# Row sums of attention partly on GpSimd, kept weight chunks and more staging in an attention and ternary-FFN kernel

## What was changed

In blocks 0 to 2, ten of the 16 steps no longer send their exponentials through the ones matmul. GpSimd adds the `pt` buffers of these steps into `acc` (nine adds of 128 x 1024 and one of 128 x 512 that folds the halves), and one plain f32 matmul of `acc` with a column of ones joins the sum in the block's last step. The exponential that reuses a buffer waits for the add as well. These blocks take 19 chunks each where they took 21, later blocks more, and three chunks in five of the absolute sums of gate and up are ScalarE's. The last 16 gate and up chunks that are summed are loaded into space that x transposed has left (`keep`), and GpSimd takes them from there, so they are not loaded twice. Four more staging buffers lie in the space of v, in use after attention; all loads are issued by the SyncE queue, where ScalarE issued 21. The loads of x for tiles 1 to 3 wait for one step each instead of the end of attention, and tile 1's is issued ahead of the last weight loads.

```diff
-N_LAST = 162
+SUMB = (0, 1, 2)
+SUMJ = (1, 2, 3, 5, 6, 7, 9, 10, 11, 13)
+N_LAST = 165
...
-        for _c in range(4):
+        for _c in (1, 2, 3):
             CH.append((1, _w, _r, _c))
+for _w in (0, 1):
+    for _r in range(NHC):
+        CH.append((1, _w, _r, 0))
...
-        ON_ACT[_i] = _i % 2 == 1
+        ON_ACT[_i] = _i % 5 in (1, 3, 4) if _w < 2 else _i % 2 == 1
...
+ATT_TWO = [(4, 7, 10)] * 3 + [(1, 4, 7, 10, 13)]
+ATT_TWO += [(1, 3, 5, 7, 9, 11, 13)] * 3 + [range(6)]
...
-        k = 2 if _j in (1, 4, 7, 10, 13) else 1
+        k = 2 if _j in ATT_TWO[_b] else 1
...
+KEPT = range(NGU1 - 16, NGU1)
+MOVED = range(NGU1, NGU1 + 16)
...
     def sp_program(sy):
...
             elif t < 4:
-                sy.wait_ge(sm["av"], 128)
+                sy.wait_ge(sm["av"], 125 + t)
...
         def w_load(i):
+            if i in MOVED:
+                return
+            if i in KEPT:
+                sy.wait_ge(sm["pv"], NQB)
+                sy.dma_start(out=keep[i - KEPT[0]][:], in_=src
+                             ).then_inc(sm["kl%d" % (i - KEPT[0])], 16)
+                return
...
-        while n_ld < N_ATT or PREV[n_ld] < N_ATT:
+        x_load(1)
+        while n_ld < NCH and (PREV[n_ld] is None or PREV[n_ld] < N_ATT):
             w_load(n_ld)
             n_ld += 1
-        for t in (1, 2, 3):
-            x_load(t)
+        x_load(2)
+        x_load(3)
...
     def pool_program(gp):
...
+        def row_sums(b, j):
+            g, n = 16 * b + j, SUMJ.index(j)
+            if n == 0:
+                return
+            gp.wait_ge(sm["pexp"], g + 1)
+            if n > 1:
+                gp.wait_ge(sm["sa"], SA[g] - 1)
+            gp.tensor_tensor(acc[:], acc[:] if n > 1 else pt[:, (g - 1) % 3, :, :].bitcast(F32),
+                             pt[:, g % 3, :, :].bitcast(F32), ALU.add
+                             ).then_inc(sm["sa"], 1)
+            if j == SUMJ[-1]:
+                gp.wait_ge(sm["sa"], SA[g])
+                gp.tensor_tensor(acc[:, 0, :], acc[:, 0, :], acc[:, 1, :], ALU.add
+                                 ).then_inc(sm["sa"], 1)
...
     def dve_program(v):
...
-                for i in FFN_CH.get((t, ob), []):
-                    chunk(i)
...
     def act_program(s):
...
                 if g >= 3:
                     s.wait_ge(sm["av"], g - 2)
+                    if g - 3 in SA:
+                        s.wait_ge(sm["sa"], SA[g - 3])
...
-                    if i in NEXT:
-                        s.wait_ge(sm["wq"], FREE[i][1])
-                        n = NEXT[i]
-                        s.dma_start(out=wst[SLOT[n]][:], in_=rows(wdT, CH[n][2])
-                                    ).then_inc(sm["wl%d" % SLOT[n]], 16)
...
         def attend(g):
...
+            if b in SUMB and j in SUMJ:
+                i.then_inc(sm["av"], 1)
+                return
             for c in range(2):
                 kc = 2 * j + c
+                if b in SUMB and kc == 31:
+                    pe.wait_ge(sm["sa"], SA[b, "end"])
+                    pe.matmul(ps_y[0:1, 1, :], onesf[:, 0:1], acc[:, 0, :],
+                              start=False, stop=False)
                 i = pe.matmul(ps_y[0:1, 1, :], ones_r[:, 0:1], pt[:, g % 3, c, :],
                               start=(kc == 0), stop=(kc == 31))
             i.then_inc(sm["av"], 1)
```

More of the change, by code:

```diff
@@ L34 @@
 NSTM = 176
+NSTX = 4
 NXT = 4
@@ L58 @@
 QUANT = [(0, 0)]
+SUMS = []
 FREE = {}
@@ L62 @@
     if _p == 1:
-        ABS_COL[_i] = _cv + _ca
-        ON_ACT[_i] = _i % 2 == 1
+        ABS_COL[_i] = 32 * _w + (_r if _w == 2 else 4 * _r + _c)
+        ON_ACT[_i] = _i % 5 in (1, 3, 4) if _w < 2 else _i % 2 == 1
         if ON_ACT[_i]:
@@ L70 @@
             FREE[_i] = ("wav", _cv)
+        SUMS.append((_cv, _ca))
     else:
@@ L123 @@
 N_FB = 20
-FFN_CH = {}
+FFN_CH, FFN_AT = {}, {}
 _left = NCH - _n
@@ L127 @@
     k = _left * (_z + 1) // N_FB - _left * _z // N_FB
-    FFN_CH[(_z // NOB, _z % NOB)] = list(range(_n, _n + k))
+    FFN_CH[_z] = list(range(_n, _n + k))
+    for _i in FFN_CH[_z]:
+        FFN_AT[_i] = _z
     _n += k
 assert _n == NCH
-NEXT = {}
+KEPT = range(NGU1 - 16, NGU1)
+MOVED = range(NGU1, NGU1 + 16)
+SLOT, USE, PREV = [], [], []
+_cnt, _last = [0] * (NST + NSTX), [None] * (NST + NSTX)
 for _i in range(NCH):
-    if PREV[_i] is not None and PREV[_i] >= N_ATT:
-        NEXT[PREV[_i]] = _i
+    if _i in KEPT:
+        SLOT.append(None)
+        PREV.append(None)
+        USE.append(0)
+        continue
+    _s = (_i if _i < NGU1 else _i - 16) % NST if _i < ND1 else _i % NSTL
+    if ND1 <= _i < NSTM:
+        _s = (0, 9, 1, 10, 2, 11, 3, 12, 4)[_i % 9]
+    if _i >= NSTM:
+        _s = min([_z for _z in (*range(NSTL), *range(NST, NST + NSTX)) if _z < NST
+                  or _last[_z] is None or (_z >= NST + 2 and FFN_AT[_i] <= 2 * NOB)],
+                 key=lambda _z: -2 if _last[_z] is None else FFN_AT.get(_last[_z], -1))
+    SLOT.append(_s)
+    PREV.append(_last[_s])
+    if _i not in MOVED:
+        _cnt[_s] += 1
+    USE.append(_cnt[_s])
+    _last[_s] = _i
+SA = {}
+_n = 0
+for _b in SUMB:
+    for _j in SUMJ:
+        SA[16 * _b + _j] = _n + max(SUMJ.index(_j), 1)
+    _n += len(SUMJ)
+    SA[_b, "end"] = _n
 MX_AT = [2, 2, 3, 2, 2, 3, 2, 2, 3, 2, 2, 3, 2, 2, 0, 0]
@@ L142 @@
         "pq", "pk", "pv", "pvt", "eq", "ek", "ev", "evt",
-        "mx", "mxr", "mcol", "mrow", "rsc", "ss", "pexp", "av", "hev", "wob",
+        "mx", "mxr", "mcol", "mrow", "rsc", "ss", "pexp", "av", "sa", "hev", "wob",
         "wav", "waa", "wacc", "wsc", "wy", "wz", "wq", "wqv", "vst",
         "ve", "pw", "xf", "gd", "sil", "ud", "hm", "hf", "yd", "z2", "ov"]
-SEMS += ["wl%d" % i for i in range(NST)]
+SEMS += ["wl%d" % i for i in range(NST + NSTX)]
+SEMS += ["kl%d" % i for i in range(16)]
 SEMS += ["ldx%d" % i for i in range(NXT)]
@@ L187, in build_program @@
     mrow = at("mrow", 156, [P, 2, 512], F32R)
-    wst = [at("wst%d" % i, 160 + 4 * i if i < NSTL else 64 + 4 * (i - NSTL),
-              [P, 1024], F32) for i in range(NST)]
+    wst = [at("wst%d" % i, 160 + 4 * i if i < NSTL else 64 + 4 * (i - NSTL) if i < NST
+              else 128 + 4 * (i - NST), [P, 1024], F32) for i in range(NST + NSTX)]
+    keep = [at("keep%d" % i, 4 * i, [P, 1024], F32) for i in range(16)]
+    acc = at("acc", 192, [P, 2, 512], F32)
+    junk = at("junk", 188, [P, 2, 1024], F16)
     wof = at("wof", 184, [P, D], F32)
@@ L196, in build_program @@
     hqT = at("hqT", 128, [P, 2, NOC, P], F16)
-    xb = [at("xb0", 184, [P, D], F32), at("xb1", 144, [P, D], F32),
-          at("xb2", 148, [P, D], F32), at("xb3", 152, [P, D], F32),
+    xb = [at("xb0", 184, [P, D], F32), at("xb1", 152, [P, D], F32),
+          at("xb2", 144, [P, D], F32), at("xb3", 148, [P, D], F32),
           at("xb4", 160, [P, D], F32), at("xb5", 164, [P, D], F32)]
@@ L273, in w_load @@
             _, w, r, c = CH[i]
+            src = wsrc[w][r * P:(r + 1) * P, c * 1024:(c + 1) * 1024]
+            if i in MOVED:
[5 more added lines that the diff above has]
+                return
             if PREV[i] is not None:
@@ L276, in w_load @@
                 sy.wait_ge(sm[sem], n)
-            sy.dma_start(out=wst[SLOT[i]][:],
-                         in_=wsrc[w][r * P:(r + 1) * P, c * 1024:(c + 1) * 1024]
+            if SLOT[i] >= NST:
+                sy.wait_ge(sm["av"], 128)
+            sy.dma_start(out=wst[SLOT[i]][:], in_=src
                          ).then_inc(sm["wl%d" % SLOT[i]], 16)
@@ L292, in turn_h @@
                 sy.wait_ge(sm["yd"], t - 1)
+            else:
+                sy.wait_ge(sm["wq"], FREE[_last[NST + 2 * t + 1]][1])
             sy.dma_start_transpose(out=hqT[:, t % 2, :, :], in_=hf[:]
@@ L325, in sp_program @@
                     turn_x(0)
-        while n_ld < N_ATT or PREV[n_ld] < N_ATT:
+        x_load(1)
+        while n_ld < NCH and (PREV[n_ld] is None or PREV[n_ld] < N_ATT):
             w_load(n_ld)
             n_ld += 1
-        for t in (1, 2, 3):
-            x_load(t)
+        x_load(2)
+        x_load(3)
         for t in range(NT):
             for ob in range(NOB):
+                z = t * NOB + ob
+                while n_ld < NCH and FFN_AT.get(PREV[n_ld], -2) + 2 <= z:
+                    w_load(n_ld)
+                    n_ld += 1
                 if (t, ob) == (0, 2):
@@ L380, in w_shift @@
             _, w, r, c = CH[i]
-            gp.wait_ge(sm["wl%d" % SLOT[i]], 16 * USE[i])
-            gp.tensor_scalar(wst[SLOT[i]][:], wst[SLOT[i]][:], wscal[:, w:w + 1], MAGIC,
+            src = wst[SLOT[i]]
+            if i in MOVED:
+                src = keep[i - MOVED[0]]
+                sem, n = FREE[PREV[i]]
+                gp.wait_ge(sm[sem], n)
+            else:
+                gp.wait_ge(sm["wl%d" % SLOT[i]], 16 * USE[i])
+            gp.tensor_scalar(wst[SLOT[i]][:], src[:], wscal[:, w:w + 1], MAGIC,
                              ALU.mult, ALU.add).then_inc(sm["wy"], 1)
@@ L395, in pool_program @@
         gp.wait_ge(sm["idn"], 3)
```

(43 more changed lines are left out.)

## What the kernel has to compute

```python
q, k, v = x @ w_q, x @ w_k, x @ w_v
A = softmax(q @ k.T / sqrt(128))
x = layernorm(x + ((A @ v) * mask) @ w_o)

def weight_quant(w):
    scale = 1 / clip(mean(abs(w)), 1e-5)
    return clip(round(w * scale), -1, 1) / scale
def act_quant(x):
    scale = 127 / clip(max(abs(x), axis=-1), 1e-5)
    return clip(round(x * scale), -128, 127) / scale
def bitlinear(x, w):
    return act_quant(x) @ weight_quant(w).T

x = layernorm(x + bitlinear(silu(bitlinear(x, w_gate)) * bitlinear(x, w_up), w_down))
```

## The kernel as it stood

| what | before |
|---|---|
| time, median of 3 runs (lowest, highest) | 1762.02 us (1760.53, 1850.57) |
| the profiled execution: its time, its span | 1763.37 us, 1761.8 us |
| TensorE busy (share of the span) | 1709.5 us (97%) |
| VectorE busy | 1083.9 us (62%) |
| ScalarE busy | 460.6 us (26%) |
| GpSimd busy | 181.3 us (10%) |
| chain that ended last: TensorE, VectorE, GpSimd | 78%, 8%, 3% |
| HBM read | 136.32 MB |

### One profiled run, no edit

The page is one execution under the profiler, slowest core; times in us unless marked ns, Lnnn a source line. Parts: engine busy times, 40 slices in busy tenths (PEclk is TensorE's granted clock), DMA queues, the critical chain, the costliest instruction groups (busy, mean ns, idle before and its releaser), DMA issues.

```text
span 1761.8 us, 23411 instructions; the slowest of 8 cores (1754.3 to 1761.8 us)
## 1 busy us (share of the span) xinstructions
PE 1709.5 (97%) x7748; PEld 865.0 (49%) x7748; DVE 1083.9 (62%) x1906; ACT 460.6 (26%) x604; POOL 181.3 (10%) x202
## 2 busy tenths in 40 slices
PE   6999999997999999999999999999999999999997
PEld 4776666653344444444444444444444444444443
DVE  2488777837656666655555656666666666666642
ACT  1377788764511111111111111111111111111110
POOL 1000399014400000000000000000000000000000
PEclk9999999998999999999999999999999999999999
DMA  9999799975612222222222222222222222222112
GB/s 296 295 295 282 249 296 292 287 226 158 181 49 54 61 54 55 55 54 54 54 55 61 64 64 63 55 54 55 54 55 63 58 55 58 57 54 55 43 36 60
DMA packets 209492, 196.56 MB, mean 112 GB/s; under 512 B 174944, under 2 KB 174944, under 8 KB 208352
## 3 DMA queue, kind: packets, MB, share of 16 engines
q1 hardware_dynamic: 204480, 165.72, 34.6%
q0 software_dynamic: 1872, 18.35, 3.3%
q10 hardware_dynamic: 3024, 11.01, 2.0%
HBM read 136.32 MB, written 16.78 MB: 87 GB/s over the span
## 4 chain that ended last, share of the span: by engine, by line
PE 78%; DVE 8%; issue 4%; POOL 3%; DMA 2%; ACT 2%; SPq 0%; DVEq 0%; ACTq 0%; POOLq 0%
PE ps_y L898 25%; PE ps_a L923 20%; PE ps_a L916 19%; POOL wst L382 3%; PE ps_m L760 3%; PE ps_a L864 2%; PE ps_a L866 2%; PE ps_y L847 2%; PE ps_y L841 2%; DVE h L577 2%; DMA xb<-x 1%; PE ps_a L813 1%; PE ps_a L823 1%; DVE xb L525 1%; DVE xb L563 1%
## 5 line engine op out<-in xcount | busy, mean ns | idle before, releaser
L923 PE MATMUL ps_a<-wu,xq 128*128 128x512 fp8e4 x2048 | 487.0, 381 | 11.7 <-DVE h L577 10.7
L916 PE MATMUL ps_a<-wg,xq 128*128 128x512 fp8e4 x2048 | 487.6, 381 | 7.7 <-ACT sg L736 7.7
L736 ACT ACTIVATE sg<-ps_a,sgu 128x512 f32<-128x512 f32 x256 | 175.8, 687 | 1079.2 <-PE ps_a L916 1071.3
L898 PE MATMUL ps_y<-wd,hqT 128*128 128x512 fp8e4 x2048 | 447.3, 379 | 3.5 <-DVE xb L563 3.5
L577 DVE TENSOR_TENSOR h<-sg,ps_a 128x512 f32<-128x512 f32 x256 | 175.2, 685 | 420.8 <-PE ps_a L923 401.0
L923 PEld LDWEIGHTS ps_a<-wu,xq 128*128 128x128 f16 x2048 | 199.9, 98 | 259.6 <-issue 27.5
L916 PEld LDWEIGHTS ps_a<-wg,xq 128*128 128x128 f16 x2048 | 198.2, 98 | 253.4 <-issue 21.6
L898 PEld LDWEIGHTS ps_y<-wd,hqT 128*128 128x128 f16 x2048 | 200.2, 98 | 245.6 <-issue 4.4
L452 DVE TENSOR_REDUCE mpar<-ps_m 128x1 f32<-128x512 f32 x256 | 170.5, 686 | 84.2 <-PE ps_m L760 82.4
L580 DVE TENSOR_REDUCE hmx<-h 128x1 f32<-128x512 f32 x256 | 175.7, 686 | 27.5 <-DVE h L577 1.4
L376 POOL TENSOR_TENSOR rst<-vep,mhalf 128x1 f32<-128x1 f32 x64 | 35.1, 548 | 1354.2 <-DVE vep L510 1354.2
(11 more groups left out here) (82 smaller groups left out, 956.7 us busy)
## 6 DMA issues: line engine op xcount, KB each, us to landing
wst<-wgT SPq DMA_DIRECT2D x64, 512.0 KB, 6.2
wst<-wuT SPq DMA_DIRECT2D x64, 512.0 KB, 6.3
wst<-wdT SPq DMA_DIRECT2D x43, 512.0 KB, 6.6
xb<-x SPq DMA_DIRECT2D x32, 512.0 KB, 3.9
out<-xb SPq DMA_DIRECT2D x32, 512.0 KB, 2.6
xts<-xT POOLq DMA_DIRECT2D x7, 2048.0 KB, 16.4
wst<-wdT ACTq DMA_DIRECT2D x21, 512.0 KB, 4.5
xts<-xT POOLq DMA_DIRECT2D x4, 512.0 KB, 12.8
```

The costliest lines, as they stand in the source:

```text
L736: s.activation(sg[:, k % 2, :], ps_a[:, k % 2, :], ACTF.Silu, bias=0.0, scale=sgu[:, t % 4, 0:1]).then_inc(sm["sil"], 1)
L898: i = pe.matmul(ps_y[:, hf_, :], hqT[:, t % 2, oc, :], wd8[:, oc, hf_ * 512:(hf_ + 1) * 512], start=(oc == 0), stop=(oc == NOC - 1))
L916: i = pe.matmul(ps_a[:, k % 2, :], xq[:, t % 2, ic, :], wg8[:, ic, ob * 512:(ob + 1) * 512], start=(ic == 0), stop=(ic == NHC - 1))
L923: i = pe.matmul(ps_a[:, 2 + k % 2, :], xq[:, t % 2, ic, :], wu8[:, ic, ob * 512:(ob + 1) * 512], start=(ic == 0), stop=(ic == NHC - 1))
```

## Timing with the edit

New time over old: 0.9934, so faster.

The kernel takes 1749.93 us after the change (median of four runs, 1748.79 to 1750.66), against 1761.49 us before (median of four): 11.6 us less, a ratio of 0.9934 with a 95% interval of 0.9917 to 0.9951.

The account below looks back on a forecast made before the run. The prediction took TensorE to set the pace in attention, and VectorE's wait for tile 1's x to idle it at the FFN start: 1762 - 11 + 3 - 8 = 1746 us, range 1732 to 1764 in 8 of 10 cases.

Parts of the forecast that it names:

- TensorE sheds 11 us in attention: Attention blocks 0 to 2: 60 row-sum matmuls of 0.229 us leave (13.7 us), three f32 matmuls of 1 us each join.
- tight spots: Attention: VectorE at 31.6 us of about 34 in blocks 0 to 2, ScalarE as full; GpSimd 36 of 38 in 4 to 6.
- the give-back of 3 us: Attention: 3 us of TensorE's 11 us gain taken off again, because the other engines are nearly full.
- GpSimd's adds fit in: Blocks 0 to 2: nine adds at twice 1.169 us and a half-sized one take some 22 us of 34.
- the strongest way to the other side: Blocks 0 to 2: GpSimd's adds take 4 us or more, exponentials wait for buffers, blocks pass 38 us; time about 1775 us.
- Blocks 4 to 6, where GpSimd has 36 of 38 us to do, are tight: Later attention blocks: GpSimd gets 23 chunks a block, about 31 operations or 36 us of 38.
- the early load and the staging bring 8 of 13.5 us: FFN start: TensorE lacks 9.8 and 3.7 us; earlier load of tile 1's x and extra staging recover 8 us.
- The wait named: FFN start, 370 to 404 us: VectorE waits for tile 1's x, loaded in 16.73 us behind weight loads; TensorE lacks 9.8 us.
- The credit to the staging: FFN start: the extra staging buffers share with the early x load in the 8 us credited.

## Afterwards

### Why the time came out as it did, and where the prediction was right and wrong

The main cause of the measured gain of 11.6 us is the order of one load. The x of the FFN's second tile, tile 1, is now loaded ahead of the weight loads that follow attention; with that load alone put back behind them the changed kernel took 1760.62 us against 1749.93, 10.7 us more, and the start of the FFN, from the end of attention to the first down projection, went from 97.8 back to 108.0 us (107.9 before the change). The order is needed, but it is not enough: put alone into the kernel before, it shortened that stretch by 4.6 us and left the time at 1761.98 us (ratio 0.9980, 0.9953 to 1.0008). The row sums on GpSimd add about 4.5 us: with them back on TensorE the changed kernel took 1754.41 us. Attention's last block, block 7, takes 1.9 us back.

The prediction forecast 1746 us, between 1732 and 1764, and a change within 2%; the time lies in the range, which is 32 us wide and holds the kernel before as well. Two of its terms were off in opposite directions: on the mean core attention gave 2.8 us where 8 were forecast, and the start of the FFN 10.1 where 8 were. That the sum comes within 4 us of the time is in part luck.

- *TensorE sheds 11 us in attention, of which 3 are given back for tight spots.* The 60 row-sum matmuls left as said. The plain f32 matmul, allowed 1 us, takes 0.95 us on the chain of waits. But blocks 0 to 2 shortened by 4.9 us only: this is the step that failed, the give-back of 3 us, which should have been 6 in these blocks and 8 in all of attention. It rested on busy time: VectorE was counted at 31.6 us of work a block, which fits into 34, and that count was right (31.0 measured). ScalarE, called as full, has 28.5 us. VectorE's work comes in lumps, though, a 1.21 us sum of absolute values between maxima of 0.69 us, and TensorE can run ahead of it by two score buffers only. In steps of ten matmuls TensorE hid the lumps, with 0.2 us of waits for the maxima in the three blocks; in steps of eight it waits for them, 3.9 us in ten waits. With VectorE's absolute sums cut to 64 of 1024 columns these waits were gone and the three blocks fell from 118.2 to 112.5 us, 10.6 us less than before the change, nearly the 11 that had been counted.
- *GpSimd's adds fit in.* Right. They were put at twice its 1.17 us scalar operation and take 2.40 us, 22.9 us in a block for the 22 that were counted. The Trainium skill, in "GPSIMD Engine Reference", section "Engine selection", puts two-input elementwise work there at about twice VectorE's time, with one-input work near line rate; no run here has such an add on VectorE, but on GpSimd the trace agrees in kind, with 2.40 us for the two-input add and 1.25 for the scalar operation of the same size. With eight of nine adds cut to a sixteenth the time stayed at 1751.06 us, so what was named as the strongest way to the other side, adds so slow that the exponentials wait, was not near.
- *Blocks 4 to 6, where GpSimd has 36 of 38 us to do, are tight.* They lost nothing (blocks 3 to 6 took 152.8 us before and 153.0 after). The loss is in block 7, which the prediction did not look at: 30.6 us before, 32.5 after. It now takes 20 weight chunks where it took 18 and begins with six steps of two chunks each, in a block whose steps have no maxima and are short. On the slowest core VectorE waits 5.6 us for loads of down chunks there, and TensorE 1.7 us for exponentials that ScalarE gets to late, where the kernel before shows none of the first and 0.4 us of the second. The block is as long with the row sums on TensorE, so they are not its cause. Neither the order of the chunks nor their number was undone by itself; that they are the cause is argued from these waits and not shown.
- *At the start of the FFN the early load and the staging bring 8 of 13.5 us.* They brought 10.1. The wait named was the right one: 9.4 us in which TensorE idled while VectorE waited for tile 1's x. The credit to the staging was wrong: without it the kernel took 1748.03 us, no slower.
- *The early load moves a wait of its own.* This the prediction did not foresee. The next thing on tile 1's way is the DMA that transposes its quantized rows, and that is issued behind the same weight loads. With the early load alone, on the kernel before, it landed after 23.27 us, TensorE waited 10.1 us for it, and the start of the FFN gained 4.6 us; in the changed kernel it landed after 13.54 us, and TensorE waited 3.9 us for it. The two kernels differ in that ScalarE's queue, too, was loading weights in the first, while in the second all loads go through SyncE, and in the chunks left after attention (30 and 27). The Trainium skill, in "DMA: Bandwidth & Descriptors", section "Queues, rings and completion order", says that each DMA engine takes turns between the queues that have work for it, packet by packet, and that SyncE's and ScalarE's queues sit on the same 16 engines. By that a second busy queue would stretch what lies in the first, and the two landing times agree with it; but no run changed the queue alone, so what makes the early load worth 10.2 us of that stretch here and 4.6 there is not settled.

### What to carry to other kernels

When work is taken off the engine that sets the pace, look at what the next engine has to do within a single step, and how many buffers lie between the two: at 84% busy an engine with lumps of 1.2 us already set the pace of steps of 1.8 us (eight matmuls of 0.229 us). Where a stage begins behind a burst of loads, follow the first tile's whole way (load, statistics, transposition) through the queue, since moving one of its transfers ahead leaves the next one behind the same burst. More prefetch buffers are no gain there if they lengthen the burst in front of a transfer that TensorE waits for: here the kernel took 1749.93 us with four more and 1748.03 us without.

### What the runs showed of the hardware that was not expected

- A DMA transposition of 128 x 1024 f16 values from SBUF to SBUF landed after 3 to 6 us where little was queued, after 10 to 15 us behind a burst of weight loads, and after 18 to 24 us behind such a burst with a second queue loading as well (ranges over the eight cores). On the slowest core of each run, SyncE itself was held up in issuing it for 1.2 to 1.4 us in the quiet case, and for 4.2, 7.0 and 11.7 us in the others.
- A plain f32 matmul of 512 columns with one column of weights shows as two instructions that take 0.95 us together; two of the fp32r kind take 0.47.
